# A top-2 mixture of experts over all tokens, computed for the two chosen experts of each token through expert-sorted slots in DRAM

## The chip, the cores and the metric

One Trainium2 chip, all 8 cores, each running the same program on its own data. The metric is device time in microseconds of the slowest core. Runs are told by their median; the profile is one execution, shown for its slowest core.

## What is computed

Two batches of 2048 tokens of width 128 pass through five layers. A core has all 2048 tokens of one batch and returns its quarter of them.

```
x = x + 0.5 * ffn0(layernorm(x))      # top-1 of 8 experts, each one 128x128
x = x + attention(layernorm(x))
x = x + 0.5 * ffn0(layernorm(x))
x = x + 0.5 * ffn1(layernorm(x))      # top-2 of 8 experts
x = x + gated_delta(x)                # a recurrence over all tokens, chunked
x = x + 0.5 * ffn1(layernorm(x))
```

The layer that the change touches is the first `ffn1`; H is 128 and F is 512:

```
gate = softmax(xf @ gate_w + gate_b)
topv, topi = top_k(gate, 2)
topv = topv / topv.sum(-1, keepdims=True)
combine = (one_hot(topi, E) * topv[..., None]).sum(1)
def body(acc, (w1e, b1e, w2e, b2e, ce)):
    h = relu(xf @ w1e + b1e)
    y = h @ w2e + b2e
    return acc + y * ce[:, None]
```

All tokens of a batch need this layer, because the recurrence behind it reads them all. The last `ffn1` is needed for a core's own 512 tokens only; the change leaves it as it is.

## The kernel before

Tokens lie in 16 tiles of 128 rows (`X`), four tiles to a group. `build` runs the layers one after the other, each in blocks of its own; a block ends with a barrier of all five engines, so a layer starts when the slowest engine of the one before is done. Inside a block each engine works through its own list in the order in which it is written, and semaphores order the engines. Nothing reorders the lists.

Matrix products that need more than the short float format are written as three products (`three_products`, L75): high by high, high by low and low by high part, where the high part is a rounded copy (`float32r`) made by ScalarE and the low part the difference. Profile rows name a product as out<-moving,stationary.

- First block of `build`: SP loads X, ScalarE's queue loads small weights, `ewh` and `ewl` are split, row statistics are taken.
- `first_mixture` (rows `mix_...`): the top-1 mixture, all 8 experts for all tokens. For each tile TensorE makes 6 products of 512 columns, VectorE weighs four experts into X, ScalarE the other four into `side`, and GpSimd adds those up (`pairs` L431, `side_total` L437). It runs twice, before and after attention. The first time SP also loads the weights of `ffn1` (`expert_w`, both w1 and w2) ahead.
- `second_mixture` (rows `ffn_...`): called with name "ffn1" for all 16 tiles. A step is one expert for one group of 512 tokens, so 8 experts by 4 groups are 32 steps; up (w1, hidden units on partitions), relu and rounding on ScalarE (`hf` L943, `hh` L949), the low part on VectorE (`hl` L858), down (w2), then VectorE weighs the result with a row of coefficients (L870) and adds it up (L877). The coefficient rows go to DRAM and come back broadcast to all partitions (L917). The weights' high and low parts (`w1h`, `w1l`, `w2h`, `w2l`) are made inside this stage, for two experts ahead, by ScalarE (L933, L934) and GpSimd (L903, L904). At its end the totals are transposed back and added to X.
- `gated_delta` follows (rows `in_`, `gd_`, `sc_`, `out_`), with `second_mixture` as "ffn2" for the own tiles at the end.

## Time and profile before

| what | value |
|---|---|
| median of 3 runs | 915.03 us (913.7 to 916.54) |
| span of the profiled execution, core 2 | 893.3 us; all cores 887.4 to 893.3 |
| time of the profiled execution beside its span | not given by the page; the median is 21.7 us above the span |
| TensorE / VectorE / ScalarE / GpSimd busy | 74% / 66% / 51% / 31% of the span |
| second top-1 mixture | 220.6 to 267.9 us |
| first top-2 mixture | 267.9 to 511.6 us |

Busy shares are averages over layers with different limits, so they are read by stage. A matmul's duration in the profile is from its start to its modelled end; neighbours overlap, and the distance between two starts is what a stream of them costs.

### The profile page before, as it was taken

The page shows a single profiled execution, that of the slowest core. Times are in us where ns is not written, and L with a number is a line of the kernel's source. Part 1 is how long each engine was busy: PE and PEld are TensorE (multiplying, and loading weights), DVE is VectorE, ACT ScalarE, POOL GpSimd, SP SyncE. Part 2 cuts the span into 40 slices and gives each one's busy share as a digit, 9 for nine tenths or more (in the row PEclk, how much of TensorE's full clock was granted, in tenths as well). Part 3 has the DMA queues.
Part 4 walks back from the last instruction along what each step waited for, and adds up shares of the span by engine and source line. Part 5 has one row for each costly group of instructions (what it writes and reads, how often), then busy time and mean ns, then how long its engine had stood idle before and what let it go on. Part 6 is the DMA issues. An engine that isn't in the chain of part 4 may idle for free. (4 is left out here: it accounts for less than half of the span.)

```text
span 893.3 us, 11412 instructions; the slowest of 8 cores (887.4 to 893.3 us)
## 1 busy us (share of the span) xinstructions
PE 661.6 (74%) x3707; PEld 517.9 (58%) x3707; DVE 591.5 (66%) x1349; ACT 459.7 (51%) x1077; POOL 281.0 (31%) x388
## 2 busy tenths in 40 slices
PE   1967799996986529999999537629713698972887
PEld 1756699995765418777778314424203586751665
DVE  3688677874597316777777758865999434534576
ACT  1364666662374408888888245428601222322775
POOL 2284000001384001111110098746478711022430
PEclk9987999999695859999999856758955556995789
DMA  3630000000000123234442000001120311006021
GB/s 84 178 73 1 1 1 1 2 1 1 3 1 1 22 42 48 43 49 48 47 47 38 1 0 0 0 2 31 44 53 12 88 27 22 2 1 188 7 57 44
DMA packets 65066, 29.28 MB, mean 33 GB/s; under 512 B 27304, under 2 KB 62064, under 8 KB 65008
## 3 DMA queue, kind: packets, MB, share of 16 engines
q1 hardware_dynamic: 58608, 26.75, 15.9%
q10 hardware_dynamic: 6400, 1.81, 1.0%
q8 instruction: 30, 0.49, 0.2%
q14 instruction: 28, 0.23, 0.1%
HBM read 25.06 MB, written 3.49 MB: 32 GB/s over the span
## 5 line engine op out<-in xcount | busy, mean ns | idle before, releaser
L858 DVE TENSOR_TENSOR ffn_hl<-ffn_hf,ffn_hh 128x512 fp32r<-128x512 f32 x160 | 118.6, 774 | 51.2 <-ACT ffn_hh L949 49.4
L943 ACT ACTIVATE ffn_hf<-psum,b1T 128x512 f32<-128x512 f32 x160 | 108.6, 685 | 66.8 <-PE psum L75 65.6
L75 PE MATMUL psum<-ffn_xh,ffn_w1h 128*128 128x512 f32 x160 | 68.0, 425 | 37.8 <-DVE ffn_hl L858 37.8
L949 ACT ACTIVATE ffn_hh<-ffn_hf 128x512 fp32r<-128x512 f32 x160 | 95.6, 623 | 0.0
L75 PE MATMUL psum<-ffn_xl,ffn_w1h 128*128 128x512 f32 x160 | 65.9, 412 | 0.0
L75 PE MATMUL psum<-ffn_xh,ffn_w1l 128*128 128x512 f32 x160 | 65.5, 409 | 0.0
L75 PE MATMUL psum<-ffn_hh,ffn_w2h 128*128 128x512 f32 x160 | 65.2, 408 | 0.0
L75 PE MATMUL psum<-ffn_hh,ffn_w2l 128*128 128x512 f32 x160 | 64.2, 401 | 0.0
L75 PE MATMUL psum<-ffn_hl,ffn_w2h 128*128 128x512 f32 x160 | 63.9, 399 | 0.0
L903 POOL TENSOR_TENSOR ffn_w1l<-expert_w,ffn_w1h 128x512 fp32r<-128x512 f32 x8 | 10.3, 1294 | 163.2 <-ACT ffn_w2h L934 163.2
L594 DVE TENSOR_TENSOR attn_pTl<-psum,attn_pTh 128x512 fp32r<-128x512 f32 x64 | 42.3, 684 | 28.8 <-ACT attn_pTh L685 28.8
L75 PEld LDWEIGHTS psum<-ffn_xh,ffn_w1h 128*128 128x128 f32 x160 | 31.9, 199 | 49.9 <-DVE ffn_hl L858 43.3
L685 ACT ACTIVATE attn_pTh<-psum 128x512 fp32r<-128x512 f32 x64 | 36.9, 598 | 27.5 <-PE psum L751 27.1
L675 ACT ACTIVATE attn_prob<-psum,attn_neg_bias 128x512 f32<-128x512 f32 x64 | 43.1, 686 | 14.0 <-DVE attn_neg_bias L588 14.0
L139 POOL MEMSET mix_power<- 128x16 f32 x2 | 0.2, 111 | 150.2 <-POOLq L40 135.1
L465 ACT ACTIVATE mix_side<-psum,mix_coef 128x128 f32<-128x128 f32 x128 | 36.3, 371 | 12.7 <-PE psum L75 12.7
L584 DVE TENSOR_REDUCE attn_chunk_max<-psum 128x1 f32<-128x512 f32 x64 | 41.1, 682 | 1.1 <-PE psum L75 1.1
L751 PE MATMUL psum<-ident,attn_prob 128*128 128x128 f32 x256 | 36.3, 272 | 1.9 <-DVE attn_pTl L594 1.5
L75 PE MATMUL psum<-attn_pTh,attn_vh 128*128 128x256 f32 x128 | 37.4, 293 | 0.0
L394 DVE SCALAR_TENSOR_TENSOR X<-psum,mix_coef,X 128x128 f32<-128x128 f32 x128 | 35.4, 344 | 2.1 <-PE psum L75 1.8
L75 PEld LDWEIGHTS psum<-ffn_xh,ffn_w1l 128*128 128x128 f32 x160 | 31.7, 198 | 7.8
L75 PE MATMUL psum<-attn_pTh,attn_vl 128*128 128x256 f32 x128 | 36.2, 283 | 0.0
(362 smaller groups left out, 1831.2 us busy)
## 6 DMA issues: line engine op xcount, KB each, us to landing
ffn_coef_rows<-coef_scratch SPq DMA_DIRECT2D x8, 1024.0 KB, 29.0
expert_w<-in_L_ffn_w_dram SPq DMA_DIRECT2D x2, 1024.0 KB, 7.8
expert_w<-in_L_ffn_w_dram SPq DMA_DIRECT2D x8, 256.0 KB, 7.6
gd_expert_w<-in_L_ffn_w_dram SPq DMA_DIRECT2D x2, 1024.0 KB, 7.9
gd_expert_w<-in_L_ffn_w_dram SPq DMA_DIRECT2D x8, 256.0 KB, 7.4
ffn_coef_rows<-coef_scratch SPq DMA_DIRECT2D x8, 256.0 KB, 4.9
X<-in_x_dram SPq DMA_DIRECT2D x4, 256.0 KB, 7.1
L_blocks<-sc_Lt SPq DMA_DIRECT2D x32, 32.0 KB, 1.7
```

What stands on the lines that cost most here:

```text
L75: ins = pe_nc.tensor.matmul(out, a, b, start=(start and n == 0), stop=(stop and n == 2), skip_group_check=skip)
L394: ins = nc.vector.scalar_tensor_tensor(x, out(k, e), weight(g * GT + k, e), x, ALU.mult, ALU.add)
L465: nc.scalar.activation(side[:, k, e - E // 2, :], out(k, e), ACT.Copy, scale=weight(t, e))\
L584: ins = nc.vector.tensor_reduce(cmax[:, c:c + 1], psum[:, c, :], AX.X, ALU.max)
L594: nc.vector.tensor_tensor(turned(pTl, i, c), four(TB[c % 2]), turned(pTh, i, c).bitcast(F32), ALU.subtract)\
L675: nc.scalar.activation(prob[:, c * 512:(c + 1) * 512], psum[:, c, :], ACT.Exp, bias=nbias[:, i % 2:i % 2 + 1], scale=SCALE, accum_out=rsum ...
L685: nc.scalar.activation(turned(pTh, i, c), four(TB[c % 2]), ACT.Copy).then_inc(ph_ready, 1)
L751: ins = nc.tensor.transpose(psum[:, TB[c % 2], k * P:(k + 1) * P], prob[:, cols], ident[:])
L858: nc.vector.tensor_tensor(hl[:, n % 2, c, :], hf[:, c, :], hh[:, n % 2, c, :].bitcast(F32), ALU.subtract)\
L903: nc.gpsimd.tensor_tensor(w1l[:, e % DEPTH, :], w1[:, e, :], w1h[:, e % DEPTH, :].bitcast(F32), ALU.subtract)
L943: nc.scalar.activation(hf[:, c, :], psum[:, HB[c], :], ACT.Relu, bias=W.b1T[:, e * FC + c:e * FC + c + 1]).then_inc(hf_ready, 1)
L949: nc.scalar.activation(hh[:, n % 2, c, :], hf[:, c, :], ACT.Copy).then_inc(hh_ready, 1)
```

## The change

The first top-2 mixture (`second_mixture` "ffn1") is replaced by `routed_mixture`. It works on two halves of 8 tiles. For each half it ranks the 8 experts per token, counts with two products how many rows every expert has before each row, and gives each of the two choices of a token a slot. The slots of an expert start on a new tile of 128; in the worst case a half needs `SLOT_TILES` = 23 tiles, and 23 are always computed (46 for both). GpSimd writes each normalized row to its two slots in DRAM by indirect DMAs (16 a half, 128 rows each), SP loads slots back four tiles at a time, TensorE runs one step per slot tile with the expert's weights at an address held in a register, SP stores each result tile to DRAM, and GpSimd gathers two results for every token by indirect DMAs (16 a half). VectorE weighs and adds them. In a step the tokens are now stationary and the weights moving: up is 512 columns wide, then the hidden rows are transposed, and down is 128 columns wide. Empty slots must hold numbers, so the slot rows of both halves are filled with zeros at the start of the program. The high and low parts of all 8 experts' weights are made in the second `first_mixture` (`ExpertParts`), and stay.

The diff, cut to its core:

```diff
+                    if parts is not None:
+                        parts.gpsimd_low(pool, parts.GPSIMD[g - 1])
                     for k in range(GT):
                         add_up(g, k)
+                if parts is not None:
+                    parts.gpsimd_low(pool, parts.GPSIMD[GROUPS - 1])
...
+                        parts.scalar_high(act, range(2 * g, 2 * g + 2))
...
+    GPSIMD = ((0, 1, 2, 3), (4, 5, 6, 7), (8, 9, 10), (11, 12, 13, 14, 15))
...
+    def gpsimd_low(self, pool, numbers):
+        for n in numbers:
+            raw, high, low = self.nth(n)
+            pool.wait_ge(self.high_ready, n + 1)
+            self.nc.gpsimd.tensor_tensor(low, raw, high.bitcast(F32), ALU.subtract).then_inc(self.low_ready, 1)
...
+                def combine(h, t):
+                    c1, c2 = routes[h].c1, routes[h].c2
+                    x = X[:, h * HALF_TILES + t, :]
+                    dve.wait_ge(back[t], (h + 1) * 32)
+                    chain.link(v.scalar_tensor_tensor(x, yg[:, t, 0, :], c1[:, t:t + 1], x, ALU.mult, ALU.add))
+                    ins = v.scalar_tensor_tensor(x, yg[:, t, 1, :], c2[:, t:t + 1], x, ALU.mult, ALU.add)
+                    ins.then_inc(combined, 1)
...
+                def scatter(h):
+                    pool.wait_ge(routes[h].slots_ready, 1)
+                    pool.wait_ge(xn_ready, (h + 1) * HALF_GROUPS)
+                    rows = A["slot_rows"][h]
+                    for t in range(HALF_TILES):
+                        for k in range(2):
+                            g_.indirect_dma_start(
+                                rows, bass.IndirectOffsetOnAxis(ap=routes[h].slot[:, k, t:t + 1], axis=0),
+                                xn[:, h * HALF_TILES + t, :], None).then_inc(placed[h], 16)
+                def gather(h):
+                    for n in range(4):
+                        pool.wait_ge(stored[n], 16 * len(range(n, (h + 1) * SLOT_TILES, 4)))
+                    if h >= 1:
+                        pool.wait_ge(combined, h * HALF_TILES)
+                    rows = A["slot_out"][h]
+                    for t in range(HALF_TILES):
+                        for k in range(2):
+                            g_.indirect_dma_start(
+                                yg[:, t, k, :], None, rows,
+                                bass.IndirectOffsetOnAxis(ap=routes[h].slot[:, k, t:t + 1], axis=0)).then_inc(back[t], 16)
...
+                for q in range(RING):
+                    load(0, q)
+                for n in range(N):
+                    h, j, q, k = where(n)
+                    sp.wait_ge(y_out, n + 1)
+                    sp.dma_start(A["slot_out"][h][j * P:(j + 1) * P], y[:, n % 4, :]).then_inc(stored[n % 4], 16)
+                    if k == 0:
+                        if q + RING < LOADS:
+                            load(h, q + RING)
+                        elif h + 1 < HALVES:
+                            load(h + 1, q + RING - LOADS)
...
+                def up(n):
+                    h, j, q, k = where(n)
+                    if j == 0:
+                        pe.wait_ge(routes[h].at_ready, 1)
+                    if k == 0:
+                        pe.wait_ge(sxl_ready, group(h, q) + 1)
+                    if n >= 2:
+                        pe.wait_ge(hf_ready, n - 1)
+                    at[n] = pe.value_load(routes[h].at[0:1, j:j + 1], min_val=0, max_val=(E - 1) * F)
+                    par, tok = group(h, q) % 2, slice(k * P, (k + 1) * P)
+                    out, cols = psum[:, UP[n % 2], :], bass.ds(at[n], F)
+                    mm(out, pick[:], b1[:, cols], start=True, stop=False)
+                    three_products(nc, out, (sxh[:, par, tok], sxl[:, par, tok]), (parts.w1h[:, cols], parts.w1l[:, cols]),
+                                   start=False).then_inc(up_ready, 1)
+                def turn(n):
+                    pe.wait_ge(hf_ready, n + 1)
+                    if n >= 2:
+                        pe.wait_ge(hl_ready, n - 1)
+                    for c in range(FC):
+                        ins = nc.tensor.transpose(psum[:, TURN[n % 2], c * P:(c + 1) * P], hf[:, n % 2, c * P:(c + 1) * P],
+                                                  ident[:])
+                    ins.then_inc(turned, 1)
+                def down(n):
+                    pe.wait_ge(hl_ready, n + 1)
+                    if n >= 2:
+                        pe.wait_ge(y_out, n - 1)
+                    for c in range(FC):
+                        rows, cols = slice(c * P, (c + 1) * P), bass.ds(at[n] + c * D, D)
+                        ins = three_products(nc, psum[:, Y[n % 2], 0:D], (hh[:, n % 2, rows], hl[:, n % 2, rows]),
+                                             (parts.w2h[:, cols], parts.w2l[:, cols]), start=(c == 0), stop=(c == FC - 1))
+                    ins.then_inc(y_ready, 1)
...
+                turn_slots(0, 0)
+                turn_slots(0, 1)
+                up(0)
+                turn(0)
+                up(1)
+                for n in range(N):
+                    h, j, q, k = where(n)
+                    if n + 1 < N:
+                        turn(n + 1)
+                    if n + 2 < N:
+                        up(n + 2)
+                    down(n)
+                    if k == 0:
+                        if q + 2 < LOADS:
+                            turn_slots(h, q + 2)
+                        elif h + 1 < HALVES:
+                            turn_slots(h + 1, q + 2 - LOADS)
...
+SLOT_TILES = (2 * HALF_TILES * P + E * (P - 1)) // P
...
+                sp.wait_ge(nothing_ready, 1)
+                for h in range(HALVES):
+                    sp.dma_start(A["slot_rows"][h].rearrange("(p n) d -> p (n d)", p=P), nothing[:])\
+                        .then_inc(W.slots_cleared, 16)
+                sp.wait_ge(W.slots_cleared, HALVES * 16)
...
+                nc.gpsimd.memset(nothing[:], 0.0).then_inc(nothing_ready, 1)
...
-        first_mixture(nc, "mix2", X, ident, psum, W, A)
+        split = ExitStack()
+        parts = ExpertParts(lambda n, s, dt: split.enter_context(nc.sbuf_tensor(n, s, dt)), sem("parts_high"),
+                            sem("parts_low"), nc, weights)
+        first_mixture(nc, "mix2", X, ident, psum, W, A, parts=parts)
+        routed_mixture(nc, "moe", X, W.mv, ident, psum, W, A, parts, M)
+        split.close()
         experts.close()
-        second_mixture(nc, "ffn1", X, W.mv, ident, psum, W, A, weights)
```

GpSimd in the second top-1 mixture, at the border of token groups 0 and 1, before (mix_pairs and mix_side_total are the sums of `side`):

```order
L431 TENSOR_TENSOR mix_pairs<-mix_side 128x256
L437 TENSOR_TENSOR mix_side_total<-mix_pairs 128x128
L431 TENSOR_TENSOR mix_pairs<-mix_side 128x256
L437 TENSOR_TENSOR mix_side_total<-mix_pairs 128x128
L431 TENSOR_TENSOR mix_pairs<-mix_side 128x256
```

and now:

```order
L438 TENSOR_TENSOR mix_side_total<-mix_pairs 128x128
L1054 TENSOR_TENSOR w1l<-expert_w,w1h 128x512
L1054 TENSOR_TENSOR w2l<-expert_w,w2h 128x512
L1054 TENSOR_TENSOR w1l<-expert_w,w1h 128x512
L1054 TENSOR_TENSOR w2l<-expert_w,w2h 128x512
L432 TENSOR_TENSOR mix_pairs<-mix_side 128x256
```

Four of the weights' subtractions have moved between the sums of two groups; 4, 3 and 5 more stand behind the next three groups.

TensorE in the middle of the top-2 mixture, before: a quarter of the next step's up, then a quarter of this step's down, and so on through all steps.

```order
L75 MATMUL psum<-ffn_xh,ffn_w1h 128x512
L75 MATMUL psum<-ffn_xl,ffn_w1h 128x512
L75 MATMUL psum<-ffn_xh,ffn_w1l 128x512
L75 MATMUL psum<-ffn_hh,ffn_w2h 128x512
L75 MATMUL psum<-ffn_hl,ffn_w2h 128x512
L75 MATMUL psum<-ffn_hh,ffn_w2l 128x512
```

and now one slot tile's step: the hidden rows' transposes, the load of the expert's address (moe_at), up with the b1 product in front, and the first two of down's twelve products:

```order
L1575 MATMUL psum<-ident,moe_hf 128x128 x4
L1561 TENSOR_LOAD moe_at
L1561 ISA x2
L1564 ISA
L1564 MATMUL psum<-moe_b,moe_pick 128x512
L76 REGISTER_ALU
L76 MATMUL psum<-w1h,moe_sxh 128x512
L76 REGISTER_ALU
L76 MATMUL psum<-w1l,moe_sxh 128x512
L76 MATMUL psum<-w1h,moe_sxl 128x512
L76 REGISTER_ALU
L76 MATMUL psum<-w2h,moe_hh 128x128
```

A row of products without anything between them has become products with register instructions between them: 13 and one TENSOR_LOAD a step, where none stood.

GpSimd in the new mixture, from the last group's statistics to its end:

```order
L1397 TENSOR_SCALAR moe_var_eps<-mean_var 128x4
L1398 TENSOR_TENSOR moe_rstd<-moe_var_eps,moe_power 128x4
L1399 MEMSET moe_bdiag 64x1024
L1400 MEMSET moe_b 128x4096
L1375 DMA slot_rows<-moe_xn,moe_slot 2944x128 x32
L1389 DMA moe_gathered<-slot_out,moe_slot 128x128 x32
```

In that place stood the 16 subtractions that went to the stage ahead; GpSimd had no DMA before.

## Rows read from the trace of the kernel before

**Rows 1.** The page's head and busy shares, and the mixture's last and next's first row.

```profile
span 893.3 us, 11412 instructions; the slowest of 8 cores (887.4 to 893.3 us)
...
PE 661.6 (74%) x3707; PEld 517.9 (58%) x3707; DVE 591.5 (66%) x1349; ACT 459.7 (51%) x1077; POOL 281.0 (31%) x388
...
511.56 0.11 POOL L1321 MEMSET in_power<- 128x16 f32 x1 [48.32 <-POOLq L40]
```

**Rows 2.** Windows by stage: stretch, length, busy per engine, granted clock, DMA share, GB/s.

```profile
core 2: us, PE busy (x) PEld busy (x) DVE busy (x) ACT busy (x) POOL busy (x), PEclk, DMA share, GB/s
267.86:511.56 243.70, 197.84 (x833) 158.04 (x833) 161.09 (x297) 163.57 (x282) 27.70 (x25) 0.89 0.28 35
340.00:500.00 160.00, 158.90 (x677) 126.19 (x676) 120.88 (x168) 137.31 (x236) 17.55 (x12) 1.00 0.36 43
```

**Rows 3.** Order of time, mid-stage, TensorE: start, duration, engine, line, operation.

```profile
343.23 0.40 PE L75 MATMUL psum<-ffn_hh,ffn_w2h 128*128 128x512 f32 x1
...
343.47 0.39 PE L75 MATMUL psum<-ffn_hl,ffn_w2h 128*128 128x512 f32 x1
...
343.70 0.39 PE L75 MATMUL psum<-ffn_hh,ffn_w2l 128*128 128x512 f32 x1
```

**Rows 4.** Order of time, the hole behind the first coefficient rows.

```profile
302.49 1.14 ACT L949 ACTIVATE ffn_hh<-ffn_hf 128x512 fp32r<-128x512 f32 x2
328.89 0.75 DVE L870 SCALAR_TENSOR_TENSOR ffn_totals<-psum,b2T,ffn_coef_rows 128x512 f32<-128x512 f32 x1 [30.43 <-DMA ffn_coef_rows<-coef_scratch]
```

**Rows 5.** A memset, the first block's end, and windows at the start.

```profile
226.13 1.80 POOL L279 MEMSET mix_bdiag<- 128x2048 f32 x1
...
16.99 0.11 POOL L139 MEMSET mix_power<- 128x16 f32 x1 [15.14 <-POOLq L2360]
...
5.00:10.00 5.00, 0.00 (x0) 0.00 (x0) 0.00 (x0) 0.00 (x0) 0.00 (x0) 1.00 0.93 236
...
30.00:40.00 10.00, 9.63 (x31) 6.76 (x31) 5.00 (x15) 2.65 (x10) 2.00 (x4) 1.00 0.89 261
```

**Rows 6.** Weight parts in the old stage (groups), and GpSimd's sums in time.

```profile
L904 POOL TENSOR_TENSOR ffn_w2l<-expert_w,ffn_w2h 128x512 fp32r<-128x512 f32 x8 | 12.6, 1570 | 0.0
L903 POOL TENSOR_TENSOR ffn_w1l<-expert_w,ffn_w1h 128x512 fp32r<-128x512 f32 x8 | 10.3, 1294 | 163.2 <-ACT ffn_w2h L934 163.2
...
L933 ACT ACTIVATE ffn_w1h<-expert_w 128x512 fp32r<-128x512 f32 x8 | 5.0, 621 | 2.6 <-PEq L40 2.6
...
262.62 0.74 POOL L431 TENSOR_TENSOR mix_pairs<-mix_side 128x256 f32<-128x256 f32 x1
263.44 0.59 POOL L437 TENSOR_TENSOR mix_side_total<-mix_pairs 128x128 f32<-128x128 f32 x1
264.00 0.72 POOL L431 TENSOR_TENSOR mix_pairs<-mix_side 128x256 f32<-128x256 f32 x1
```

**Rows 7.** A mixture's front in time, and the same in the last mixture's chain.

```profile
267.89 0.87 DVE L1028 BATCH_NORM_STATS2 ffn_stats<-X 128x6 f32<-128x128 f32 x4 [0.78 <-PEq L40]
268.80 0.38 DVE L1031 BATCH_NORM_AGGREGATE mean_var<-ffn_stats 128x2 f32<-128x6 f32 x4
...
270.73 1.11 DVE L159 TENSOR_SCALAR ffn_xn<-X,mean_var,ffn_rstd 128x128 f32<-128x128 f32 x4 [0.38 <-POOL ffn_rstd L148]
...
293.09 0.29 DVE L258 TENSOR_TENSOR ffn_two<-ffn_tmp,ffn_top 128x128 f32<-128x128 f32 x1
...
823.51 1.13 PE psum L167 x4
...
824.66 0.61 ACT ffn_xT L295
...
825.31 1.89 PE psum L323 x8
...
827.45 0.20 DVE ffn_top L237
```

**Rows 8.** DMAs: two issues in time, three landings.

```profile
346.66 0.36 SPq L917 DMA_DIRECT2D ffn_coef_rows<-coef_scratch  x1
...
890.07 0.38 SPq L923 DMA_DIRECT2D out_dram<-X  x1
...
844.54 1.43 DMA coef_scratch<-ffn_coefT
...
out_dram<-X SPq DMA_DIRECT2D x1, 256.0 KB, 2.3
...
sc_L_blocks<-L_blocks SPq DMA_DIRECT2D x2, 256.0 KB, 3.4
```

**Rows 9.** Attention in time: records of 128 columns, then products of 256 columns.

```profile
78.77 1.06 PE L727 MATMUL psum<-wv,attn_xT 128*128 128x128 f32 x8
...
110.20 0.28 PE L75 MATMUL psum<-attn_pTh,attn_vh 128*128 128x256 f32 x1
110.32 0.28 PE L75 MATMUL psum<-attn_pTl,attn_vh 128*128 128x256 f32 x1
```

More of the change, by code:

```diff
@@ L6 @@
 F32R = mybir.dt.float32r
+I32, U32 = mybir.dt.int32, mybir.dt.uint32
 ALU = mybir.AluOpType
@@ L349, in tensor_bias, with first_mixture @@
                               self.bdiag[:, g * GW:(g + 1) * GW], start=True, stop=True).then_inc(self.bias_ready, 1)
-def first_mixture(nc, name, X, ident, psum, W, A, ahead=None):
+def first_mixture(nc, name, X, ident, psum, W, A, ahead=None, parts=None):
     with ExitStack() as ctx:
@@ L473, in _ @@
                         weigh_side(g, k)
+                    if parts is not None:
+                        parts.scalar_high(act, range(2 * g, 2 * g + 2))
             @block.tensor
@@ L1014, in _, with __init__, nth, scalar_high @@
                     ins.then_inc(back_ready, 1)
+class ExpertParts:
+    GPSIMD = ((0, 1, 2, 3), (4, 5, 6, 7), (8, 9, 10), (11, 12, 13, 14, 15))
+    def __init__(self, sb, high_ready, low_ready, nc, weights):
+        self.nc, self.weights, self.high_ready, self.low_ready = nc, weights, high_ready, low_ready
+        self.w1h, self.w1l, self.w2h, self.w2l = (sb(n, [P, E * F], F32R) for n in ("w1h", "w1l", "w2h", "w2l"))
+    def nth(self, n):
+        e, second = divmod(n, 2)
+        cols = slice(e * F, (e + 1) * F)
+        if second:
+            return self.weights.w2[:, e, :], self.w2h[:, cols], self.w2l[:, cols]
+        return self.weights.w1[:, e, :], self.w1h[:, cols], self.w1l[:, cols]
+    def scalar_high(self, act, experts):
+        if experts[0] == 0:
+            self.weights.wait(act)
+        for e in experts:
+            for n in (2 * e, 2 * e + 1):
+                raw, high, _ = self.nth(n)
+                self.nc.scalar.activation(high, raw, ACT.Copy).then_inc(self.high_ready, 1)
+    def gpsimd_low(self, pool, numbers):
[3 more added lines that the diff above has]
+            self.nc.gpsimd.tensor_tensor(low, raw, high.bitcast(F32), ALU.subtract).then_inc(self.low_ready, 1)
@@ L2274, in mask @@
         return consts[:, at[0] - w:at[0]]
-    M.upto, M.after, M.ones, M.bmask, M.hmask = (mask(w) for w in (P, P, P, VAL, H))
+    M.upto, M.after, M.ones, M.bmask, M.hmask, M.steps, M.numbers = (
+        mask(w) for w in (P, P, P, VAL, H, HALF_TILES, SLOT_TILES))
     M.L_blocks, M.T_blocks = A["L_blocks"], A["T_blocks"]
@@ L2308, in gated_delta @@
         second_mixture(nc, "ffn2", X[:, own, :], W.mv[:, own, :], ident, psum, W, A, weights, out)
-MASK_COLS = 3 * P + VAL + H
+HALVES = 2
+HALF_TILES = TILES // HALVES
+SLOT_TILES = (2 * HALF_TILES * P + E * (P - 1)) // P
+SLOTS = SLOT_TILES * P
+LOAD = 4
+LOADS = -(-SLOT_TILES // LOAD)
+MASK_COLS = 3 * P + VAL + H + HALF_TILES + SLOT_TILES
 def masks():
@@ L2320, in masks @@
     hmask = (r // KD) == np.arange(H)[None, :]
-    return np.concatenate([upto, after, ones, bmask, hmask], axis=1).astype(np.float32)
+    steps = np.broadcast_to(P * np.arange(HALF_TILES)[None, :], (P, HALF_TILES))
+    numbers = np.broadcast_to(np.arange(SLOT_TILES)[None, :], (P, SLOT_TILES))
+    return np.concatenate([upto, after, ones, bmask, hmask, steps, numbers], axis=1).astype(np.float32)
 def build(nc, A, out):
@@ L2354, in build @@
         W.ewh, W.ewl = (experts.enter_context(nc.sbuf_tensor(n, [P, E * D], F32R)) for n in ("ewh", "ewl"))
+        A["slot_rows"], A["slot_out"] = (
+            [nc.dram_tensor(f"{n}{h}", (SLOTS, D), F32, kind="Internal").ap() for h in range(HALVES)]
+            for n in ("slot_rows", "slot_out"))
+        A["b1_parts"] = nc.dram_tensor("b1_parts", (2, E * F), F32, kind="Internal").ap()
+        W.slots_cleared = sem("slots_cleared")
+        W.placed, W.back = [sem(f"placed{h}") for h in range(HALVES)], [sem(f"back{n}") for n in range(HALF_TILES)]
         A["coef_scratch"] = nc.dram_tensor("coef_scratch", (P, P), F32, kind="Internal").ap()
@@ L2359, in build @@
               nc.sbuf_tensor("b1raw", [E * FC, P], F32) as b1raw, nc.sbuf_tensor("b2raw", [E, D], F32) as b2raw,
-              nc.sbuf_tensor("stats", [P, TILES, 6], F32) as stats, nc.Block() as block):
+              nc.sbuf_tensor("stats", [P, TILES, 6], F32) as stats,
+              nc.sbuf_tensor("nothing", [P, SLOT_TILES * D], F32) as nothing, nc.Block() as block):
             @block.sync
@@ L2365, in _ @@
                     sp.dma_start(X[:, tiles, :], x_dram[:, tiles, :]).then_inc(x_loaded, 16)
+                sp.wait_ge(nothing_ready, 1)
+                for h in range(HALVES):
+                    sp.dma_start(A["slot_rows"][h].rearrange("(p n) d -> p (n d)", p=P), nothing[:])\
+                        .then_inc(W.slots_cleared, 16)
+                sp.wait_ge(W.slots_cleared, HALVES * 16)
             @block.gpsimd
```

381 lines of the change are left out of this document (380 added, 1 removed).

## The prediction

> **What bounds the kernel now.** I read the windows by stage first, then the order of time inside the stage that is replaced. The top-2 mixture over all tokens runs from 267.86 to 511.56 us, 243.7 us of a span of 893.3 [rows 1, 2]. From 340 to 500 us TensorE is busy for 158.9 of 160 us at the full 2.4 GHz, while VectorE, ScalarE and GpSimd are not [rows 2]: the middle is TensorE's. Its 128x512 products start 0.23 us apart (343.23, 343.47, 343.70) though one is said to last 0.40, since they overlap [rows 3]. 32 steps of 24 products at 0.232 are 178 us. The rest is a start of 22 us, a tail of about 11, and one hole: VectorE and TensorE stand from 302.5 to 329 for the coefficient rows from DRAM [rows 4]. This stage feeds the next through barriers, so its microseconds count one for one.
>
> **What the change takes away.** All 243.7 us go. Per core the products stream 32x24x512 = 393,000 columns. The new ones stream, for each of 46 slot tiles, 4x512 (one for b1, three for w1), 4x128 of transposes, 12x128 for w2 and 128 for turning the slots: 4,224 columns, 194,000 in all. So the work does not fall to a quarter, but to a half: padding (5,888 slots for 4,096 chosen rows), the transposes and the bias product take the rest. And the w2 products are four times shorter, so what one costs beside its columns counts.
>
> **What it adds, term by term.**
>
> *Start of the kernel, +7.* SP now sends two stores of 1.5 MB of zeros and its barrier waits for them. The memset before them (2,944 columns) is estimated at 2.6 us from 1.80 for 2,048. DMA moves 236 GB/s at a share of 0.93 from 5 to 10 us, and 261 later [rows 5]: 3.0 MB are 12 us. The queues are full until about 11, so this lands at 23 to 24 instead of the block's end at 16.9 [rows 5]. Bounds +2 (other bandwidth left over) and +11.
>
> *Second top-1 mixture, +20.* GpSimd gets 16 subtractions of 128x512 in front of and between its sums. One takes 1.29 to 1.57 us [rows 6]; in the old stage they were hidden under TensorE. Here GpSimd is full already: 0.74 + 0.60 us of every 1.37 us tile [rows 6]. ScalarE's 16 roundings (0.62 each) run beside it. 16x1.3 = 21, less what small gaps take up: +20 (bounds +12, +24). The last five stand alone behind the last sum.
>
> *Front of the new stage, 44.6.* Statistics and first rows as before: VectorE starts the rows 2.9 us after the stage's start [rows 7]. Then transposes 1.13, copy 0.61, logits 1.89 for a group and 1.9 more for the second [rows 7], so logits at 10.4. Choosing is 12 linked small operations, the places 14. One costs 0.22 at 128x32 and 0.32 at 128x128 [rows 7]; 0.24 for 128x64: 2.9 and 3.2, with 0.9 for the counts between. Slots are known at 17.4. Sixteen indirect scatters follow on GpSimd. The trace has no DMA from GpSimd. Lower bound: SP issues a plain one of 128 rows in 0.36 to 0.38; upper: a DRAM store lands in 2.3 [rows 8]. I take 1.2, about the middle, since neither row is nearer to a store of 128 scattered rows: 19.2, then 2 to land, one load of 256 KB at 3.4 [rows 8], transposes, copy and subtraction 2.5: 44.6. Behind TensorE's wait for those first slots stand all 46 steps, and nobody has other work by then. The second half's routing (done 35 us in) hides under the scatters, its own scatters under the steps. Gathering the first half waits on GpSimd for 23 stores, with the second half's gathers behind it, and takes 19 us of the 94 that the second 23 steps last.
>
> *46 steps, s each.* In order TensorE does turn(n+1), up(n+2), down(n). ScalarE has 0.60 + 0.69 and VectorE 0.69 + 0.2 a step plus their share of the slot copies, under 1.5 us, and two steps of buffers, so both hide. TensorE's own execution: 4 products at 0.232 [rows 3], 5 transposes at 0.11 (8 records of 128 columns take 1.06 us, 0.112 apart) [rows 9], and 12 products of 128 columns, which no row has. Lower bound: the same kind with 256 columns stands 0.12 apart [rows 9]. Upper: four full-precision products of 128 columns stand as those 8 records, so one is 0.224. The nearest row is the 256 column one, same precision and same load: 0.12. Sum 0.93 + 0.55 + 1.44 = 2.9 us; by the upper bound 4.2.
>
> The Trainium skill speaks for a lower price: TensorE: Matmul & The Clock Gate, "Back-to-back issue gap", puts a sustained stream of 128-column products at about 81 ns each, by which the twelve would be 0.97 us, and 46 steps 22 us less in execution; no row here has such a product.
>
> But now the address of each expert's weights is in a register. A step issues 21 load-and-product pairs, a TENSOR_LOAD and 13 register or ISA instructions, all in TensorE's one queue. No register load on TensorE stands in the trace. A pair is issued in 0.112 at least as fast as that row; half of it, 0.056, I take for each register instruction. For the load the ends are 0 and 1.43, the shortest trip to DRAM and back [rows 8]; 1.0, nearer the long end, since it too is a read of memory whose answer the queue waits for. Issue: 21x0.112 + 13x0.056 + 1.0 = 4.1 us, above the 2.9 of execution. I take s = 4.1: 188.6 us. Bounds 2.9 (all issued ahead) and 6.3 (0.224 a product, 4.2, and 0.73 + 1.43 not covered).
>
> The Trainium skill, DMA: Bandwidth & Descriptors, "Latency and other measured facts", names a floor of about 600 ns for a tensor load; by it s would be 3.7 and the total 18 us less.
>
> *Tail, 32.* Pipeline fill 4; last store 2.3; sixteen gathers at 1.2 are 19.2, nothing left to hide them; landing 2; last combine 0.7; statistics of half the rows 2.9 (0.87 for four and 0.38 [rows 7]); exit 1.3.
>
> **Sum:** 7 + 20 + 44.6 + 188.6 + 32.4 - 243.7 = +48.9 us. The profiled span of 893.3 becomes 942. The page gives no time of the profiled execution but its span; the median of the runs, 915.0, lies 21.7 above it, taken as unchanged: 964.
>
> **Rivals.**
>
> *TensorE is not issue-bound (faster).* Place: the step loop. If the sequencer gets ahead of the array, s = 2.9, and 46 steps give back 55 us; if besides a slot transfer costs 0.6 instead of 1.2, front and tail give 19. Then -25: 890. For it: the transposes and the 512-column products before each load are 1.4 us of queued work, and the old stage ran without any gap. Against: a load each step, read just before it is used. It decides below s = 3.0 with the other terms as they are. 0.24.
>
> *Short products at full-precision price (slower still).* 0.224 apiece: execution 4.2, with part of the load showing, s = 5.3: +55 on top, 1019. For: nothing of this precision below 256 columns is in the trace. Against: at 512 and 256 columns it is single-pass, 0.232 and 0.12. 0.18.
>
> *Slot transfers one by one.* If each indirect DMA holds GpSimd for its 2.3 us, 32 exposed ones add 35: 999. For: they are 64 transfers of only 64 KB. Against: nothing waits between them. 0.07. The Trainium skill speaks against this change here: DMA: Bandwidth & Descriptors, "Rules for kernel authors", says that transfers under 64 KB pay mostly overhead, and its fit for GpSimd DMAs is 2.0 us plus bytes, about 2.15 each; by that rule, the rival's time.
>
> *Between forecast and break-even*, s of 3.0 to 3.6: 0 to +26, 928 and about it, 0.13, of it 0.03 within 0.3%.
>
> *The work is not cut.* That no product is saved is excluded by the count of columns.
>
> **The numbers.** The forecast (issue-bound, s 3.6 to 4.7, 941 to 992) has 0.38; with the cases above that is 1. Faster by over 0.3% (what this kernel's measurement can tell) 0.24, within 0.03, slower 0.73. The range takes in most of the fast rival and of the short-product one: 893 to 1035.
>
> **What would show it.** Right: old stage gone; a step period near 4.1 us with TensorE under 80% busy and its gaps put down to issue; second top-1 mixture 20 us longer with GpSimd last; scatters 1.2 apart; the first block ending near 24; gathers bare at the end. Wrong: a period at 3 us or below (faster), 128-column products 0.2 us apart (slower still), or ScalarE or VectorE as the loop's releaser, which I give no time.

## The result and the profile after

The changed kernel takes 949.4 us (median of 6 runs, 945.6 to 962.9); the kernel before, on the same chip, 913.8 (6 runs, 911.3 to 916.5). The ratio is 1.041, 95% interval 1.037 to 1.045: slower. The forecast was 964, in 893 to 1035.

The time is that of the slowest core, and here it lies 1.7 us above the longest span. Some executions, of either kernel, have cores at a lower granted clock, and the ratios leave them out where they can be told apart. First the cores of the profiled run of 945.6 us: span, mean granted clock.

```profile
core 0: 887.3 us, clock 0.818
core 1: 893.6 us, clock 0.806
core 2: 893.4 us, clock 0.812
core 3: 895.8 us, clock 0.804
core 4: 939.0 us, clock 0.766
core 5: 943.9 us, clock 0.772
core 6: 925.6 us, clock 0.794
core 7: 929.1 us, clock 0.799
```

Before, all eight ended at 887.4 to 893.3 [rows 1]. Cores 0 to 3 still end at 887 to 896. Nearly the whole loss is on cores 4 to 7, 32 to 50 us beyond core 1, and in all six runs the longest core was one of these. So there are two questions: what the change costs on core 1, and what comes on top on the long die.

**Core 1.** The stage borders and the transfers, by GpSimd in order of time:

```profile
25.90 0.11 POOL L140 MEMSET mix_power<- 128x16 f32 x1 [21.57 <-POOLq L2987]
...
230.39 0.11 POOL L140 MEMSET mix_power<- 128x16 f32 x1 [135.85 <-POOLq L41]
...
288.75 0.45 POOL L438 TENSOR_TENSOR mix_side_total<-mix_pairs 128x128 f32<-128x128 f32 x1
289.16 1.26 POOL L1054 TENSOR_TENSOR w2l<-expert_w,w2h 128x512 fp32r<-128x512 f32 x1
...
294.09 1.25 POOL L1054 TENSOR_TENSOR w2l<-expert_w,w2h 128x512 fp32r<-128x512 f32 x1
296.12 0.11 POOL L1393 MEMSET moe_power<- 128x16 f32 x1 [0.77 <-POOLq L41]
...
314.43 1.30 POOL L1375 DMA_INDIRECT slot_rows<-moe_xn,moe_slot  x1 [4.46 <-DVE moe_slot L1148]
316.00 0.96 POOL L1375 DMA_INDIRECT slot_rows<-moe_xn,moe_slot  x1 [0.26 <-issue]
317.23 0.96 POOL L1375 DMA_INDIRECT slot_rows<-moe_xn,moe_slot  x1 [0.27 <-issue]
...
488.87 0.94 POOL L1389 DMA_INDIRECT moe_gathered<-slot_out,moe_slot  x1 [46.46 <-DMA slot_out<-moe_y]
...
507.06 0.94 POOL L1389 DMA_INDIRECT moe_gathered<-slot_out,moe_slot  x1 [0.27 <-issue]
514.22 0.11 POOL L1932 MEMSET in_power<- 128x16 f32 x1 [6.21 <-POOLq L41]
```

Beside core 2 of the kernel before, the first block ends at 25.9 instead of 16.99 [rows 5]: +8.9. The second top-1 mixture lasts 65.7 us instead of 47.2, with five subtractions alone at its end: +18.5. The new stage lasts 218.1 instead of 243.7 [rows 2]: -25.6. That is +1.8 in all. An indirect transfer of 128 rows holds GpSimd 0.96 us and the next starts 1.23 us after it.

TensorE inside a step, in order of time, in the same core:

```profile
399.59 0.62 PE L1575 MATMUL psum<-ident,moe_hf 128*128 128x128 f32 x4
...
400.51 0.39 PE L76 MATMUL psum<-w1l,moe_sxh 128*128 x1
...
400.75 0.39 PE L76 MATMUL psum<-w1h,moe_sxl 128*128 x1
...
400.98 0.22 PE L76 MATMUL psum<-w2h,moe_hh 128*128 x1
...
401.15 0.27 PE L76 MATMUL psum<-w2h,moe_hl 128*128 x1
...
401.26 0.27 PE L76 MATMUL psum<-w2h,moe_hh 128*128 x1
...
401.37 0.28 PE L76 MATMUL psum<-w2l,moe_hh 128*128 x1
```

and the register loads and the copies of y (count, ns least/median/most, first and last start):

```profile
L1561 PEldq TENSOR_LOAD <-moe_at x46: 297/302/497, 341.6 to 479.5; - x46
```

```profile
L1279 DVE COPY moe_y<-psum x46: 278/292/293, 353.7 to 486.3; 128x128 f32<-128x128 f32 x46
```

The w2 products of 128 columns start 0.11 us apart, w1's of 512 columns 0.24. A load takes 0.30 us, and TensorE shows no gap in this step. 45 periods take 132.6 us: a step is 2.95 us, where 4.1 was forecast.

**The long die.** A die here is cores 0 to 3 or cores 4 to 7. Two things lie on the second. Cores 4 and 5 have a lower granted clock already in attention, whose code is as before (the column before DMA share; core 1, then core 5):

```profile
116.00:206.00 90.00, 89.86 (x630) 81.26 (x629) 69.17 (x155) 61.42 (x150) 0.00 (x0) 1.00 0.00 1
```

```profile
116.00:206.00 90.00, 89.93 (x549) 82.07 (x550) 60.48 (x133) 55.54 (x134) 0.00 (x0) 0.81 0.00 1
```

The kernel before has 1.00 in that stretch on core 5. That makes core 4 start the new stage 14.5 us after core 1 (310.64 against 296.12). Cores 6 and 7 have no such loss, and core 6 reaches the stage at 293.8; yet it is 32 us longer. On it, first slots, in order of time:

```profile
342.75 0.96 POOL L1375 DMA_INDIRECT slot_rows<-moe_xn,moe_slot  x1 [0.30 <-issue]
...
345.30 0.60 ACT L1464 ACTIVATE moe_sxh<-psum 128x512 fp32r<-128x512 f32 x1 [6.61 <-remote]
...
351.58 0.95 POOL L1375 DMA_INDIRECT slot_rows<-moe_xn,moe_slot  x1 [0.30 <-issue]
354.51 0.60 ACT L1472 ACTIVATE moe_hf<-psum 128x512 f32<-128x512 f32 x1 [8.61 <-remote]
355.16 0.71 PEld L1575 LDWEIGHTS psum<-ident,moe_hf 128*128 128x128 f32 x4 [13.27 <-ACT moe_hf L1472]
```

TensorE had finished the first w1 products at 342.6; ScalarE's relu starts at 354.5, two us behind the last scatter. On core 1 the same relu starts 0.04 us after them:

```profile
344.06 0.63 PE L76 MATMUL psum<-w1h,moe_sxl 128*128 x1
...
344.73 0.60 ACT L1472 ACTIVATE moe_hf<-psum 128x512 f32<-128x512 f32 x1 [3.06 <-PE psum L76]
```

The same again beside the first half's gathers (435 to 455 us on core 6): VectorE waits 14.9 us for a product that had ended, ScalarE 11.5. In these two stretches the waits for ScalarE's or VectorE's results are not late and those for TensorE's are (experiment 6 has a core where it is otherwise). "Remote" means that the profile has no record of the releaser; cores 4 to 7 also lack some 770 to 890 of the 4,570 to 4,590 records of transfers landing that each of the others has. A late refill of instructions did not end the first of these waits: from 343 to 354.4 us the DMA queues of core 6 moved nothing but 288 packets of the scatters, and from 353.8 to 356 nothing at all. So core 6 stands 13.0 us before its first y (70.6 us into the stage, core 1 57.6) and 17.6 within the steps (150.2 against 132.6).

### The profile page after: what moved, and what is told of

It is laid out like the page before. It is cut to its first block and busy times, and to the rows that moved or that the text cites. A ratio compares the mean times of both kernels' runs of the same rounds, so it can differ in the third digit from the quotient of the medians.

```text
span 943.9 us, 12651 instructions; the slowest of 8 cores (887.3 to 943.9 us)
## 1 busy us (share of the span) xinstructions
PE 640.9 (68%) x3906; PEld 517.5 (55%) x3906; DVE 538.2 (57%) x1358; ACT 367.7 (39%) x924; POOL 343.2 (36%) x455
## 5 line engine op out<-in xcount | busy, mean ns | idle before, releaser
L1389 POOL DMA_INDIRECT moe_gathered<-slot_out,moe_slot x32 | 30.3, 946 | 162.0 <-DMA slot_out<-moe_y 153.9
L76 PE MATMUL psum<-w2l,moe_hh 128*128 x184 | 52.2, 284 | 0.0
L76 PE MATMUL psum<-w2h,moe_hl 128*128 x184 | 52.0, 282 | 0.0
L1270 DVE TENSOR_TENSOR moe_hl<-psum,moe_hh 128x512 fp32r<-128x512 f32 x46 | 31.7, 690 | 34.9 <-ACT moe_hh L1480 30.1
L1575 PE MATMUL psum<-ident,moe_hf 128*128 128x128 f32 x184 | 31.6, 299 | 28.0 <-ACT moe_hf L1472 17.5
L76 PE MATMUL psum<-w2h,moe_hh 128*128 x184 | 49.8, 270 | 0.2 <-DVE moe_hl L1270 0.2
L758 PEld LDWEIGHTS psum<-ident,attn_prob 128*128 128x128 f32 x256 | 36.1, 158 | 8.6 <-issue 1.6
L76 PE MATMUL psum<-attn_pTl,attn_vh 128*128 128x256 f32 x128 | 38.9, 304 | 0.0
L76 PEld LDWEIGHTS psum<-w2h,moe_hh 128*128 128x128 f32 x184 | 36.9, 200 | 2.5 <-issue 0.3
L1472 ACT ACTIVATE moe_hf<-psum 128x512 f32<-128x512 f32 x46 | 27.6, 599 | 27.0 <-PE psum L76 17.3
## 6 DMA issues: line engine op xcount, KB each, us to landing
slot_rows<-nothing SPq DMA_DIRECT2D x2, 1472.0 KB, 14.9
```

What stands on the lines that cost most here:

```text
L76: ins = pe_nc.tensor.matmul(out, a, b, start=(start and n == 0), stop=(stop and n == 2), skip_group_check=skip)
L758: ins = nc.tensor.transpose(psum[:, TB[c % 2], k * P:(k + 1) * P], prob[:, cols], ident[:])
L1270: v.tensor_tensor(hl[:, n % 2, :], psum[:, TURN[n % 2], :], hh[:, n % 2, :].bitcast(F32), ALU.subtract)\
L1389: g_.indirect_dma_start(yg[:, t, k, :], None, rows, bass.IndirectOffsetOnAxis(ap=routes[h].slot[:, k, t:t + 1], axis=0)).then_inc(back[t], 16)
L1472: a_.activation(hf[:, n % 2, :], psum[:, UP[n % 2], :], ACT.Relu).then_inc(hf_ready, 1)
L1575: ins = nc.tensor.transpose(psum[:, TURN[n % 2], c * P:(c + 1) * P], hf[:, n % 2, c * P:(c + 1) * P], ident[:])
```

## The experiments

Three groups of four were run, each group on a chip of its own, with the kernel before beside them: 906.6 us on the first, 896.5 on the second, 899.6 on the third (medians). "Ratio" is to that.

**1. Is it the data or the place?** Cores 4 to 7 work on the second batch, so the routing could be the cause.

```
         b, quarter = divmod(c, QUARTERS)
+        b = BATCHES - 1 - b
...
-    own_rows = [r.results[c]["out_dram"] for c in range(CORES)]
+    own_rows = [r.results[(c + CORES // 2) % CORES]["out_dram"] for c in range(CORES)]
```

> The changed kernel with the two batches exchanged between the dies: cores 0 to 3 work on what cores 4 to 7 had. In the changed kernel's profile cores 4 to 7 need 926 to 944 us and cores 0 to 3 887 to 896; ScalarE and VectorE of cores 4 to 7 stand for 7 to 16 us at a time in the step loop while GpSimd issues its indirect transfers. Theory 'die' (it hangs on where the core is): cores 4 to 7 stay 30 to 50 us longer, time 945 to 955. Theory 'data' (it hangs on the routing of the second batch): cores 0 to 3 are now the long ones by the same amount.

936.6 us, ratio 1.028 (1.023 to 1.034). Cores 0 to 3 were long, 925 to 937, and 4 to 7 at 894 to 901. Alone this reads as "data". But the next kernel, on the same chip and not exchanged, also had cores 0 to 3 long (909 to 932 against 894 to 900): there the long die was die 0 for both. It is the place, and which die it is differs from chip to chip; the second chip had die 1 long, the third die 0.

**2. The disputed term of the prediction.**

```
-                    at[n] = pe.value_load(routes[h].at[0:1, j:j + 1], min_val=0, max_val=(E - 1) * F)
+                    at[n] = n % E * F
...
-                    out, cols = psum[:, UP[n % 2], :], bass.ds(at[n], F)
+                    out, cols = psum[:, UP[n % 2], :], slice(at[n], at[n] + F)
...
-                        rows, cols = slice(c * P, (c + 1) * P), bass.ds(at[n] + c * D, D)
+                        rows, cols = slice(c * P, (c + 1) * P), slice(at[n] + c * D, at[n] + (c + 1) * D)
```

> The changed kernel without the 46 register loads of an expert's address: slot tile n goes through expert n mod 8, whatever its rows are, so the output is another one. Theory 'issue' (the prediction's: a step is bound by TensorE's instruction queue, 1.7 us of it register instructions and the load): the step falls by 1.0 to 1.7 us, the 46 steps by 46 to 78 us. Theory 'execution' (the changed kernel's profile has a step at 3.06 us on core 1, the load at 0.30): the step falls by 0.0 to 0.2 us, the kernel by 0 to 9 us, and cores 4 to 7 stay the long ones.

The addresses are constants now, so the register instructions go with the loads. 930.8 us. On core 5, of the other die:

```profile
L1279 DVE COPY moe_y<-psum x46: 279/292/293, 357.0 to 486.6; 128x128 f32<-128x128 f32 x46
```

129.6 us against 132.9 on the same core in experiment 1, with the loads (357.2 to 490.1): 0.07 us a step. The load and the register instructions cost next to nothing. The prediction's reason for 4.1 us is wrong.

**3. Indirect transfers alone, in the kernel before.**

```
+                    if M is not None and e in (3, 6):
+                        take(e // 3)
...
+                    for t in range(16):
+                        nc.gpsimd.indirect_dma_start(taken[:, t, :], None, A["x"],
+                                                     bass.IndirectOffsetOnAxis(ap=line[:, 0:1], axis=0)).then_inc(W.taken, 16)
+                    pool.wait_ge(W.taken, n * 256)
```

> The kernel before with 32 indirect gathers of 128 rows of 512 bytes added on GpSimd in the middle of its top-2 mixture, 16 before the fourth and 16 before the seventh expert's weight parts; nothing reads them. TensorE sets the pace there, GpSimd is idle. Theory 'stand' (indirect transfers issued by GpSimd hold up the other engines' instruction streams on cores 4 to 7): cores 4 to 7 become 10 to 40 us longer than cores 0 to 3, with ScalarE and VectorE standing for 5 to 15 us at a time. Theory 'hidden' (they cost nothing beside other work): no difference, ratio 1.00, and the long cores of the changed kernel have another cause.

920.5 us, ratio 1.016 (1.012 to 1.019), and neither theory: all cores got longer (907 to 917), and no die stood as in the changed kernel. GpSimd's wait shows the price:

```profile
375.14 0.94 POOL L909 DMA_INDIRECT ffn_taken<-in_x_dram,ffn_line  x1 [0.27 <-ACT ffn_w2h L951]
393.23 1.26 POOL L920 TENSOR_TENSOR ffn_w1l<-expert_w,ffn_w1h 128x512 fp32r<-128x512 f32 x1 [17.15 <-DMA ffn_taken<-in_x_dram,ffn_line]
```

The gathers landed 19.6 us after their issue here by the median, beside the coefficient rows (1,024 KB an expert) that this kernel loads, and the next expert's parts waited behind them. So 16 indirect gathers in a row do not by themselves make a die stand; the standing needs something more of the routed stage. What, no run tells.

**4. Two costs of core 1 put where engines are idle.**

```
                 ro.gpsimd_front(pool)
+                if parts is not None:
+                    parts.gpsimd_low(pool, range(13))
...
+                if parts is not None:
+                    for h in range(HALVES):
+                        sp.dma_start(A["slot_rows"][h].rearrange("(p n) d -> p n d", p=P),
+                                     W.nothing[:].unsqueeze(1).to_broadcast([P, SLOT_TILES, D]))\
+                            .then_inc(W.slots_cleared, 16)
```

> The changed kernel with two of its costs put where engines are idle: the 16 roundings of the weights at the start of the second top-1 mixture on ScalarE, 13 of the 16 subtractions right behind GpSimd's front there, 3 on VectorE in its wait for the coefficients, ahead of the sums instead of between them; and the zeros stored from a 128-column tile while the second top-1 mixture runs, with the scatter waiting for them. Theory (the terms of the sum as the profile shows them): the first block ends near 17 instead of 25.9, the second top-1 mixture takes 48 to 51 us instead of 65.7, together 23 to 27 us less on every core, 920 to 927 in all. Rival (the subtractions were hidden by what follows, or reappear as another wait): under 10 us less.

918.6 us, ratio 1.011 (1.008 to 1.015). That is 18 less than the kernel of experiment 1 on the same chip, which stands in for the changed kernel here, not 23 to 27. The first block ends at 17.9; the second top-1 mixture takes 55.5 us, not 48 to 51, since the 13 subtractions run until 252.9 and its sums start behind them. Cores 0 to 3 stay long (907 to 921 against 882 to 886).

**5. Is it the transfers beside the steps?** A second group, with the changed kernel itself on the same chip.

> The changed kernel as it is, to stand beside the three others on one chip. Expected as before by both theories: one die at 887 to 900 us, the other 25 to 45 us longer, with ScalarE and VectorE of the long die standing while GpSimd issues indirect transfers beside the steps.

934.8 us. The copies of y, on core 2 and on core 6:

```profile
L1279 DVE COPY moe_y<-psum x46: 280/292/293, 353.1 to 485.6; 128x128 f32<-128x128 f32 x46
```

```profile
L1279 DVE COPY moe_y<-psum x46: 279/292/293, 367.0 to 517.7; 128x128 f32<-128x128 f32 x46
```

The stage starts at 295.5 and 293.7: first y after 57.6 and 73.3 us, steps 132.5 and 150.7. That is +15.7 and +18.2 on the long die.

```
-                        sp.wait_ge(placed[h], 2 * HALF_TILES * 16)
+                        sp.wait_ge(placed[0], 2 * HALF_TILES * 16)
+                        sp.wait_ge(placed[1], 2 * HALF_TILES * 16)
...
+                for n in range(4):
+                    pool.wait_ge(stored[n], 16 * len(range(n, N, 4)))
                 for h in range(HALVES):
                     gather(h)
```

VectorE adds up the first half behind the last step, too.

> The changed kernel with no indirect transfer beside the steps: the first load of slots waits for the scatters of both halves, and the gathers of both halves come behind the last step. That exposes 16 more scatters and 16 more gathers, 1.23 us each on the good die: 39 us more there, 930 to 938. Theory 'beside' (on one die TensorE's signals reach ScalarE and VectorE late while GpSimd's indirect transfers run beside the step loop): the long die loses its 16 and 18 us of standing, so both dies come out within 8 us of each other, 930 to 942. Rival (that die is slower in the step loop whatever GpSimd does, for example by its clock): the difference of 25 to 45 us stays, 960 to 980.

958.9 us (4 runs, 945.7 to 978.2), above the 930 to 942 expected: in the three longer runs some cores have a mean granted clock of 0.73 to 0.77. In the run of 945.7 the dies are alike: 941.2 to 943.7 and 936.4 to 941.1. Core 6, of the long die, has a step loop like any other:

```profile
L1279 DVE COPY moe_y<-psum x46: 278/291/293, 372.5 to 505.2; 128x128 f32<-128x128 f32 x46
```

The rival (that die is slower in the steps anyway) falls. The standing in the steps needs transfers beside them.

**6. Or that they follow one another without a wait?** The expectations call this "backlog".

```
+                        if h == 1:
+                            pool.wait_ge(placed[h], (t + 1) * 32)
...
+                        if h == 0:
+                            pool.wait_ge(back[t], 32)
```

> The changed kernel with the transfers that lie beside the steps spread out: in the second half's scatters and the first half's gathers GpSimd waits for each pair to land before it issues the next, 16 transfers in about 37 us instead of 20. Theory 'backlog' (the standing comes from transfers queued behind one another): the long die's standing goes or falls to under a third, it ends within 12 us of the other, 900 to 912 in all. Rival 'beside, however slowly' (each transfer costs the long die its share): no change, 930 to 950. The other die is unchanged by both.

902.7 us (12 runs), ratio 1.0065 (1.0044 to 1.0086): 32 us less than the changed kernel beside it, from two waits. GpSimd now issues a pair, waits for it, and issues the next:

```profile
420.43 0.98 POOL L1391 DMA_INDIRECT moe_gathered<-slot_out,moe_slot  x1 [57.95 <-DMA slot_out<-moe_y]
421.72 0.95 POOL L1391 DMA_INDIRECT moe_gathered<-slot_out,moe_slot  x1 [0.30 <-issue]
425.04 0.94 POOL L1391 DMA_INDIRECT moe_gathered<-slot_out,moe_slot  x1 [2.36 <-DMA moe_gathered<-slot_out,moe_slot]
```

That core is of the long die; its 46 steps take 132.6 us (350.9 to 483.5), and those of the other three 132.5. The same number of transfers beside the same steps, spread out, costs the steps nothing. What counts is how close they follow one another, not that they are there; whether the wait does it or the lower rate (two in 3.7 to 4.8 us, two in 2.5 without the waits) is not shown. A queue that grows is not seen: the 288 packets above are 32 for each of nine transfers, so they moved at the pace of the issues.

One loss is left. The first half's scatters are not paced, and run straight into the second half's first pair. On core 5 of the long die the first y comes 68.2 us after the stage's start (57.4 to 61.0 on the other three). VectorE stands there in its own linked small operations, while TensorE is idle:

```profile
334.80 0.20 DVE L1119 RECIPROCAL moe_c<-moe_c 128x8 f32<-128x8 f32 x1 [2.66 <-remote]
336.25 0.17 DVE L1120 TENSOR_SCALAR moe_c<-moe_c 128x8 f32<-128x8 f32 x1 [1.25 <-DVE moe_c L1119]
337.71 0.17 DVE L1121 TENSOR_TENSOR moe_c<-moe_c,moe_ratio 128x8 f32<-128x8 f32 x1 [1.28 <-DVE moe_c L1120]
```

On core 4 the same three start 0.2 us apart. So it is not only TensorE's results that are taken late, and no busy step loop is needed.

Each half of it alone, in the third group (long die: cores 0 to 3; core 1 in both):

> Only the second half's scatters are paced, the first half's gathers are issued one behind the other as in the changed kernel. Theory 'backlog': the long die loses the 15 to 16 us by which its first y came late and keeps the 18 us inside the step loop, so it ends at 910 to 916 and the whole near 916. Rival (only gathers matter): 930 or more; (only scatters matter): 903 or less.

> Only the first half's gathers are paced, the second half's scatters are issued one behind the other. Theory 'backlog': the first y of the long die stays 15 to 16 us late, its step loop takes 133 us instead of 151, the whole near 916. Rivals: 930 or more if only scatters matter, 903 or less if only gathers do.

```profile
L1279 DVE COPY moe_y<-psum x46: 279/291/293, 358.7 to 509.4; 128x128 f32<-128x128 f32 x46
```

```profile
L1279 DVE COPY moe_y<-psum x46: 278/291/293, 370.3 to 502.8; 128x128 f32<-128x128 f32 x46
```

Scatters paced: 923.9 us, ratio 1.029 (1.025 to 1.033), more than the 916 expected and less than the rival's 930; stage start 294.9, so the first y comes after 63.8 and the steps take 150.7. Gathers paced: 914.0 us, ratio 1.017 (1.014 to 1.020), as expected; stage start 296.1, first y after 74.2, steps 132.5. Each wait takes away its own loss and leaves the other, but on core 1 some 6 us before the first y stay, in the same late operations of VectorE (on core 0 none does, 57.4).

**7. What bounds a step?** From the paced version, w2's low part left out of the products (the output is another one):

```
-                        ins = three_products(nc, psum[:, Y[n % 2], 0:D], (hh[:, n % 2, rows], hl[:, n % 2, rows]),
-                                             (parts.w2h[:, cols], parts.w2l[:, cols]), start=(c == 0), stop=(c == FC - 1))
+                        mm(psum[:, Y[n % 2], 0:D], hh[:, n % 2, rows], parts.w2h[:, cols], start=(c == 0), stop=False)
+                        ins = mm(psum[:, Y[n % 2], 0:D], hl[:, n % 2, rows], parts.w2h[:, cols], start=False,
+                                 stop=(c == FC - 1))
```

> The paced version with two products instead of three in each quarter of w2 (the high hidden rows by the weights' low part are left out): 8 products of 128 columns a step instead of 12. Theory 'execution' (a step is what TensorE executes, 0.11 us for each such product): a step falls by 0.44 from 2.95 us, 46 steps by 20, the whole from 902.7 to 882 to 886. Theory 'chain' (the turn waits for ScalarE's relu and VectorE's part, which TensorE's own work only just covers): less than half of it, 5 to 10 us. Theory 'issue' (4.1 us of instructions a step): as by execution, 0.112 for each pair, but the step stays above 3.5, which the profile of the changed kernel excludes already.

896.4 us, ratio 0.997 (0.9954 to 0.9987), where the paced version had 1.0065 on the second chip. On core 5:

```profile
400.10 0.68 DVE L1270 TENSOR_TENSOR moe_hl<-psum,moe_hh 128x512 fp32r<-128x512 f32 x1
400.49 0.42 PEld L1579 LDWEIGHTS psum<-ident,moe_hf 128*128 128x128 f32 x4 [1.02 <-ACT moe_hf L1476]
```

The steps take 127.1 us (350.2 to 477.3) instead of 132.5: 0.12 a step, though 0.44 of products went. TensorE then waits up to 1.0 us for ScalarE's relu. Execution and the round trip through ScalarE are nearly level; shorter products would not pay much.

**8. The versions that beat both.** Hidden parts and late zeros of 4, the waits of 6, and the parts spread over gaps of ScalarE, VectorE and GpSimd in the new stage's front:

```
-                    parts.gpsimd_low(pool, range(13))
+                    parts.gpsimd_low(pool, range(6))
...
+                parts.scalar_high(act, range(3, 8))
...
+                parts.vector_low(dve, range(9, 12))
...
+                parts.gpsimd_low(pool, range(6, 9))
```

> The version before this with late zeros and hidden parts, once more improved: only 6 subtractions and 6 roundings stay in the second top-1 mixture, ahead of its sums; 10 roundings go to ScalarE's idle front of the routed mixture, 3 subtractions to GpSimd's 4.5 us wait for the slots and 7 to VectorE's gaps there; and the transfers are paced as in the paced version. Theory: the second top-1 mixture takes 48 to 50 us instead of 55.5, the routed front at most 2 us more, so a good die ends at 876 to 882; with the backlog theory true the whole kernel is at 880 to 895 and faster than before, with it false at 905 to 918.

891.6 us, ratio 0.9895 (0.9855 to 0.9934). But the slots came 22.3 us after the stage's start, not 18:

```profile
285.81 4.55 DVE L1123 TENSOR_TENSOR moe_mask<-moe_one,moe_two 128x64 f32<-128x64 f32 x1
```

GpSimd's three subtractions lay at 286.5 to 290.2. With them on VectorE:

```
-                parts.gpsimd_low(pool, range(6, 9))
...
-                parts.vector_low(dve, range(9, 12))
+                parts.vector_low(dve, range(6, 9))
```

> The last improved version with its one flaw mended: there GpSimd's three subtractions in the wait for the slots (286.5 to 290.2 us) held VectorE's write of the mask for 4.55 us instead of 0.27, and the slots came 22.3 us after the stage's start instead of 18.0. Here VectorE takes these three too. Theory 'held' (that one write was the loss): the slots at 18 to 18.5 again, the first y 57 to 59 us after the stage's start instead of 63.8, a core at 873 to 879 and the whole kernel 4 us less than 891.6, ratio to the kernel before 0.98 to 0.985. Rival (VectorE's three more subtractions or ScalarE's roundings make the front late): first y stays at 62 us or more, no gain.

881.5 us, ratio 0.982 (0.977 to 0.987).

```profile
285.87 0.27 DVE L1123 TENSOR_TENSOR moe_mask<-moe_one,moe_two 128x64 f32<-128x64 f32 x1
```

The stage starts at 272.8 and the first y is out at 333.0: 60.2 us instead of 63.8, where 57 to 59 was expected. All cores end at 874.6 to 878.5. So the routed mixture does pay, 1.8%, once its two new costs are hidden and its transfers are paced.

## Why the prediction was right, and where it was not

Slower was right, and 949 lies near 964. But that closeness is luck: one large term was 49 us too high, and a cost of 32 to 50 us was missing. The direction is owed to the missing cost too: on core 1, which hardly has it, the stages come out at +1.8 us.

- *Start, +7:* +8.9 (25.9 against 23 to 24). Right in mechanism, a little short.
- *Second top-1 mixture, +20:* +18.5, with the five bare subtractions at the end. Right.
- *Front, 44.6:* the first product comes 46.5 us after the stage's start (342.6). The slots are known at 17.9 (forecast 17.4; its terms up to the logits add up to 9.5 with the rows, where it has 10.4), scatters are 1.23 apart (1.2), taken as the middle of two far rows. Right.
- *46 steps, 4.1 each:* this is the step that failed: "Issue: 21x0.112 + 13x0.056 + 1.0 = 4.1 us, above the 2.9 of execution." It is 2.95. The load takes 0.30, not 1.0 nor the 0.6 of its second sum, and without loads a step falls by 0.07 (experiment 2), so none of the 1.7 us for registers lies on the path. The 2.9 of execution, with 0.12 a short product (0.11 measured), was the number to take. The Trainium skill, TensorE: Matmul & The Clock Gate, "Back-to-back issue gap", with 81 ns for such a product, would have made it shorter still; 0.11 here decides against that. Fill and steps were forecast at 192.6 us and took 143.7 (342.6 to 486.3): 48.9 too much. The fill alone was 11.1, not 4, at a granted clock of 0.54.
- *Tail, 28.4 without the fill:* 27.9 (486.3 to 514.2), with 16 bare gathers 1.21 apart. Right.
- *The faster rival* named this mechanism ("if the sequencer gets ahead of the array, s = 2.9"), and gave it a break-even of 3.0. On cores 0 to 3 it is what happened: with the forecast's other terms s of 2.95 gives -4, core 1 shows +1.8 over its stages and 893.6 against 889.7 in span. Its price for the transfers (0.6) was wrong.
- *The short products at full-precision price and the transfers one by one* did not happen: 0.11 a product, and 1.21 to 1.23 from one transfer to the next.
- *Not foreseen:* the standing of one die, 13.0 + 17.6 us on core 6 (with what TensorE loses in it by restarting at 1.2 GHz, granted clock 0.50). Experiments 5 and 6 show what sets it off: indirect transfers issued one behind the other, without a wait, beside the work of the other engines. I had read "nothing waits between them" as harmless and asked only what the transfers cost GpSimd, not what they do to the engines beside it.
- *From profile to median:* I added 21.7 us, the distance of the page's span from the median of the runs. In each later run the time lies 1.7 to 3.0 us above the longest span, so the page probably shows a shorter execution than the timed ones; their cores are not on record. The predicted span of 942 and the measured 943.9 of core 5 agree only because 49 too much stands against the die's standing and 15.6 us of clock in attention.

Open is why only one die stands, and why waits end late there: in the steps those for TensorE's results, in experiment 6 VectorE's for its own. On the die that stands the records of landings are incomplete in every kernel with these transfers, paced or not, by up to some 900 of 4,597 a core; on the other die at most 64 are missing. Every run here was recorded in this way, so none tells whether the recording has a part in the standing, and with it in what pacing gains.

## What to carry to other kernels

Look at every core, not at the slowest: a change that is even on one die and 32 us worse on the other has a cause that no count of instructions shows. When GpSimd issues a row of indirect transfers beside a busy loop, let it wait for each pair to land if there is time to spare; here two such waits were worth 32 of 935 us. And don't add register work to a queue's time without a row for it: a queue that runs ahead of its engine, as here, hides it.

## What the runs showed of the hardware

- An indirect transfer of 128 rows of 512 bytes: 0.94 to 0.96 us on GpSimd, the next 1.21 to 1.23 after it, 2.2 to 2.5 to landing on core 1. Beside 1,024 KB loads of coefficient rows it landed 19.6 us after its issue by the median.
- A register load on TensorE: 0.30 us; with the step's 13 register instructions it makes up 0.07 us of the step. The Trainium skill, Runtime: NRT & Kernel Launch, "Instruction fetch mechanics", puts such a load at about 200 ns a register; this trace has 302 ns by the median.
- Products of 128 columns: 0.11 us apart at 2.4 GHz and 0.21 at 1.2 GHz (core 6 at 362 us, granted clock still 0.50 until then).
- On one die, beside indirect transfers issued without a wait, ScalarE and VectorE took results up to 14.9 us late. Paced in pairs, the same transfers cost the steps nothing.
- A small strided write of VectorE (128x64, 0.27 us) took 4.55 us while GpSimd ran three subtractions of 128x512 in a row; without them 0.27.
